# A Mamba stage with its output projection spread over the row, two ring banks, and the first convolution tap read from PSUM

**Profiler page.** How to read it: one execution, slowest core, us unless ns; L and a number is a source line. 1 busy time by engine, 2 the same in 40 slices (tenths; PEclk the granted TensorE clock), 3 DMA queues, 4 the chain that set the end, 5 groups by cost and what they waited for, 6 DMA issues and landing times. The chain is left out here.

```text
span 1964.9 us, 31691 instructions
## 1 busy us (share of the span) xinstructions
PE 1625.5 (83%) x8848; PEld 1210.4 (62%) x8849; DVE 1181.8 (60%) x2469; ACT 738.3 (38%) x1683; POOL 870.6 (44%) x1061
## 2 busy tenths in 40 slices
PE   4688988899888988889883898988998873899984
PEld 4677877787777877778762454545555873544431
DVE  4666665567666666666653899898899339200000
ACT  3555555555555555645550111111111310222221
POOL 0143233433334233442342687877887000365653
PEclk9789889898898988999896899999999555799997
DMA  4222122221222212221223312121220358244442
GB/s 162 76 87 89 34 85 98 77 98 34 86 87 87 72 59 86 87 87 45 76 87 128 116 53 54 40 54 40 53 54 19 118 203 291 49 75 76 77 75 47
DMA packets 104409, 163.20 MB, mean 83 GB/s; under 512 B 30192, under 2 KB 56816, under 8 KB 104112
## 3 DMA queue, kind: packets, MB, share of 16 engines
q1 hardware_dynamic: 90832, 134.78, 20.7%
q0 software_dynamic: 9376, 19.55, 5.6%
q10 hardware_dynamic: 4160, 8.39, 1.2%
HBM read 125.91 MB, written 35.74 MB: 82 GB/s over the span
## 5 line engine op out<-in xcount | busy, mean ns | idle before, releaser
L1204 PE MATMUL conv_whole<-kv,toep 128*128 128x512 f32 x640 | 353.4, 634 | 47.2 <-DVE prods L1144 47.1
L583 DVE SCALAR_TENSOR_TENSOR xc<-xraw,convw,xc 128x256 f32<-128x256 f32 x432 | 235.4, 602 | 206.0 <-ACT xc L429 204.3
L759 PE MATMUL ring<-xn_hi,win_hi 128*128 128x256 f32 x1088 | 328.2, 302 | 1.4 <-DVE xn_lo L571 1.4
L759 PE MATMUL ring<-xn_lo,win_hi 128*128 128x256 f32 x1088 | 314.6, 289 | 0.0
L759 PE MATMUL ring<-xn_hi,win_lo 128*128 128x256 f32 x1088 | 314.1, 289 | 0.0
L354 POOL TENSOR_TENSOR yz<-ysum,zs 128x256 f32<-128x256 f32 x128 | 94.3, 737 | 491.5 <-DVE ysum L670 491.5
L759 PEld LDWEIGHTS ring<-xn_hi,win_hi 128*128 128x128 f32 x1088 | 214.4, 197 | 21.0 <-issue 16.4
L1206 PEld LDWEIGHTS conv_half<-kv,toep 128*128 128x128 f32 x640 | 124.2, 194 | 158.0 <-issue 158.0
L759 PEld LDWEIGHTS ring<-xn_lo,win_hi 128*128 128x128 f32 x1088 | 215.3, 198 | 0.0
L759 PEld LDWEIGHTS ring<-xn_hi,win_lo 128*128 128x128 f32 x1088 | 214.1, 197 | 0.0
L463 ACT ACTIVATE mix<-mix,cum_neg 128x256 f32<-128x256 f32 (+1 forms) x512 | 182.3, 444 | 0.2
(11 more groups left out here) (243 smaller groups left out, 3355.3 us busy)
## 6 DMA issues: line engine op xcount, KB each, us to landing
mix<-sums SPq DMA_DIRECT2D x64, 768.0 KB, 6.9
xt<-in_x SPq DMA_DIRECT2D x16, 512.0 KB, 3.4
xr<-in_x SPq DMA_DIRECT2D x16, 512.0 KB, 3.4
x<-xr SPq DMA_DIRECT2D x16, 512.0 KB, 2.8
ke<-in_ctx SPq DMA_DIRECT2D x32, 256.0 KB, 3.4
x<-x ACTq DMA_DIRECT2D x4, 2048.0 KB, 20.2
toep<-padded SPq DMA_DIRECT2D x32, 256.0 KB, 3.5
xn<-xn_r SPq DMA_DIRECT2D x32, 256.0 KB, 2.0
```

The lines of the kernel that those rows point to most:

```text
L583: nc.vector.scalar_tensor_tensor(xc[:, c, :], xraw[:, c, tap:tap + SEQ], convw[:, c, tap:tap + 1], xc[:, c, :], ALU.mult, ALU.add).then_in ...
L759: mm = nc.tensor.matmul(out, l[a], r[b], start=i == 0, stop=i == len(pairs) - 1)
L1204: nc.tensor.matmul(yw[lb][:], toep[:, u, (lb - mb) * P:(lb - mb + 1) * P], kv[:, u, mb, 0:WB], start=mb == 0, stop=mb == lb)
```

**Old kernel.**

| what | value |
|---|---|
| median of 3 runs | 1968.33 us (1967.59 to 1971.39) |
| profiled execution, its time | 1966.57 us |
| profiled execution, its span | 1964.9 us |
| granted TensorE clock, whole span | 0.886 |
| TensorE busy | 1625.5 us (83%) |
| VectorE busy | 1181.8 us (60%) |
| GpSimd busy | 870.6 us (44%) |
| ScalarE busy | 738.3 us (38%) |

**Reference program.**

```python
x = x + mamba(layernorm(x))
x = x + long_conv(ctx, ctx, layernorm(x))
x = x + experts(layernorm(x))

def mamba(x):                                # 512 -> 1024 inner, 16 heads of 64, state 64
    z, xBC, dt = split(x @ W_in.T)           # 1024 | 1024 + 64 + 64 | 16
    dt  = softplus(dt + dt_bias)
    xBC = silu(conv_b + causal_conv4(xBC))   # 4 taps
    h_t = h_{t-1} * exp(dt A) + dt B x ;  y = h C + D x     # scan over 256 steps
    y   = y * silu(z)
    y   = y * rsqrt(mean(y * y) + 1e-5) * norm_w
    return y @ W_out.T
```

**Change tried.** The order of every engine's list inside a row is new. The output matmuls of product pair k follow the round of step k + 1 and accumulate in two PSUM banks of their own (`res`); the rounds share two banks instead of four. The convolved x is held in two buffers (`xc[u]`), and the loop over rows is written out twice. The first convolution tap of ScalarE reads the PSUM bank of the round where it read the padded tile. The dt columns are projected with high and low weight side by side (16 matmuls instead of 24). The decays of the last four heads of a row are taken in the first step of the next; the rsqrt of the output norm and the residual are done there too.

```diff
-        ring = [... psum_tensor(f"ring{i}", [P, 512], F32)) for i in range(4)]
+        ring = [... psum_tensor(f"ring{i}", [P, 512], F32)) for i in range(2)]
+        res = [... psum_tensor(f"res{i}", [P, 512], F32)) for i in range(2)]
...
+            def first_taps(n, r, u):          # ScalarE, called by take ahead of its copy
+                for i, c in enumerate((CT - 1,) if r == 0 else (2 * r - 2, 2 * r - 1)):
...
+                    nc.scalar.activation(tile(c, u), ring[r % 2][:, i * SEQ:(i + 1) * SEQ], ACT.Identity, bias=convb[:, c:c + 1],
+                                         scale=convw[:, c, DCONV - 1:DCONV]).then_inc(first_tap, 1)
-                    nc.scalar.activation(xc[:, c, :], xraw[:, c, DCONV - 1:DCONV - 1 + SEQ], ACT.Identity, bias=convb[:, c:c + 1],
-                                         scale=convw[:, c, DCONV - 1:DCONV]).then_inc(first_tap, 1)
...
             # ScalarE, row(n, u, ssm, ahead, load)
                     if ssm:
                         high(n, k)
                     if ahead:
+                        if k == 3:
+                            take_sums(m)
+                        if k == 0:
+                            take(m, 0, v)
+                            dt_exp(m)
+                    if ssm and k == 0:
+                        for h in range(3 * BCAST, NH):
+                            decays(n, h)
+                    if ahead:
+                        if k == 1:
+                            dt_log(m)
+                            take(m, 1, v)
+                        if k == 2:
+                            conv_silu(m, v, CT - 1)
+                            take(m, 2, v)
+                        if k == 3:
+                            conv_silu(m, v, 0, 1)
+                            take(m, 3, v)
                         if k == 4:
+                            conv_silu(m, v, 2, 3)
+                            take(m, 4, v)
                         if k == 5:
+                            conv_silu(m, v, 4, 5)
+                            z_silu(m, 5)
+                            for h in range(BCAST):
+                                decays(m, h)
                         if k == 6:
+                            for h in range(BCAST, 2 * BCAST):
+                                decays(m, h)
+                            conv_silu(m, v, 6, 7)
+                            z_silu(m, 6)
                         if k == 7:
+                            z_silu(m, 7)
                 if ahead:
+                    if load:
+                        turn_high(m + 1, 0)
+                        turn_high(m + 1, 1)
                     z_silu(m, ROUNDS - 1)
+                    for h in range(2 * BCAST, 3 * BCAST):
                         decays(m, h)
...
             # TensorE
+                if r == 0:
                     wait_for(pe, taken, ROUNDS * n)
+                elif r >= 2:
+                    pe.wait_ge(taken, ROUNDS * n + r - 1)
...
+            def row(n, u, ssm, ahead, load):
                 for k in range(KI):
                     if ssm:
                         products(n, k)
                     if ahead:
+                        if k == 3:
+                            running_sums(m)
                         if k == 4:
+                            masked(m)
+                        if k == 5:
+                            turn_x(m, v, 0)
+                            turn_x(m, v, 1)
                         round_of(m, k)
+                        if k == 7:
+                            turn_x(m, v, 2)
+                            turn_x(m, v, 3)
+                    if ssm and k > 0:
+                        out_proj(n, k - 1)
                 if ahead:
+                    round_of(m, ROUNDS - 1, load)     # turns row m + 1 between its halves
+                if ssm:
+                    squares(n)
+                    out_proj(n, KI - 1)
```

More of the change, by code:

```diff
@@ L126, in rsqrt, with rsqrt_from_variance @@
     nc.vector.wait_ge(sem, base + RSQRT_STEPS)
+def rsqrt_from_variance(nc, out, v, square, sem, base):
+    dve = nc.vector
+    steps = [lambda: dve.tensor_scalar(out.bitcast(I32), v.bitcast(I32), -0.5, float(0x5F3759DF), ALU.mult, ALU.add)]
+    steps += [lambda: dve.tensor_tensor(square, out, out, ALU.mult),
+              lambda: dve.scalar_tensor_tensor(square, square, -0.5, v, ALU.mult, ALU.mult),
+              lambda: dve.scalar_tensor_tensor(out, square, 1.5, out, ALU.add, ALU.mult)] * 3
+    for i, step in enumerate(steps):
+        dve.wait_ge(sem, base + i + 1)
+        step().then_inc(sem, 1)
+    dve.wait_ge(sem, base + RSQRT_STEPS)
 def mamba(nc, io, wt):
@@ L155, in mamba @@
         xraw = sb("xraw", [P, CT, PADT])
-        xc = sb("xc", [P, CT, SEQ])
+        xc = [sb(f"xc{u}", [P, KI, SEQ]) for u in range(2)]
+        xbc = sb("xbc", [P, SEQ])
         cmat = sb("cmat", [DSTATE, SEQ])
@@ L174, in mamba @@
         yrstd = sb("yrstd", [P, TT])
-        ring = [ctx.enter_context(nc.psum_tensor(f"ring{i}", [P, 512], F32)) for i in range(4)]
+        ring = [ctx.enter_context(nc.psum_tensor(f"ring{i}", [P, 512], F32)) for i in range(2)]
+        res = [ctx.enter_context(nc.psum_tensor(f"res{i}", [P, 512], F32)) for i in range(2)]
         tp = [ctx.enter_context(nc.psum_tensor(f"turn{i}", [P, 512], F32)) for i in range(2)]
@@ L248, in mamba, with tile @@
         TAPS = CT * (DCONV - 1)
-        DTS = 12
+        DTS = 13
         TURNS = 2 * TT
         SPLIT_X, SPLIT_Z = (1, 2), {2: 3, 4: 4}
+        def tile(c, u):
+            return xbc[:] if c == CT - 1 else xc[u][:, c, :]
         def each_row(eng, row):
[L257 to L262, removed]
+            row(-1, 1, False, True, True)
+            row(0, 0, True, True, True)
+            row(1, 1, True, True, True)
+            with eng.Fori(1, BATCH // 2 - 1) as it:
+                for u in range(2):
+                    row(2 * it + u, u, True, True, True)
+            row(BATCH - 2, 0, True, True, False)
+            row(BATCH - 1, 1, True, False, False)
         block = ctx.enter_context(nc.Block())
@@ L376, in cut, with row @@
                                             pattern=[[0, BCAST], [1, P]], channel_multiplier=-1).then_inc(cut_off, 1)
-            def row(n, ssm, ahead, load):
-                if ssm:
-                    for k in range(KI):
+            def row(n, u, ssm, ahead, load):
+                for k in range(KI):
+                    if ssm:
                         gate(n, k)
                         low(n, k)
-                if ahead:
-                    for g in range(NH // BCAST):
-                        cut(n + 1, g)
+                        if k == 0:
+                            cut(n, 3)
+                    if ahead and k in (4, 5, 7):
+                        cut(n + 1, {4: 0, 5: 1, 7: 2}[k])
             each_row(nc.gpsimd, row)
@@ L417, in z_silu, with conv_silu @@
                 wait_for(act, yz_ready, KI * (n - 1) + 2 * i + 2)
[L418 to L428, removed]
-                    nc.scalar.activation(xc[:, c, :], xraw[:, c, DCONV - 1:DCONV - 1 + SEQ], ACT.Identity, bias=convb[:, c:c + 1],
-                                         scale=convw[:, c, DCONV - 1:DCONV]).then_inc(first_tap, 1)
-            def conv_silu(n, *tiles):
+                nc.scalar.activation(zs[:, 2 * i:2 * i + 2, :].rearrange("p c t -> p (c t)"), ring[r % 2][:], ACT.Silu).then_inc(taken, 1)
+            def conv_silu(n, u, *tiles):
                 for c in tiles:
@@ L492, in split_out, with row @@
                 act.wait_ge(out_low, KI)
-            def row(n, ssm, ahead, load):
-                m = n + 1
+            def row(n, u, ssm, ahead, load):
+                m, v = n + 1, 1 - u
                 for k in range(KI):
@@ L498, in row @@
                         split_in(SPLIT_Z[k])
[L499 to L502, removed]
+                    if not ssm and k == 5:
+                        split_out()
                     if ssm:
@@ L582, in conv @@
                             dve.wait_ge(taps, TAPS * n + (DCONV - 1) * at + (tap - 1) * len(tiles) + i + 1)
-                        nc.vector.scalar_tensor_tensor(xc[:, c, :], xraw[:, c, tap:tap + SEQ], convw[:, c, tap:tap + 1],
-                                                       xc[:, c, :], ALU.mult, ALU.add).then_inc(taps, 1)
+                        nc.vector.scalar_tensor_tensor(tile(c, u), xraw[:, c, tap:tap + SEQ], convw[:, c, tap:tap + 1],
+                                                       tile(c, u), ALU.mult, ALU.add).then_inc(taps, 1)
             def dt(n, step):
@@ L693, in split_out, with row @@
                 dve.wait_ge(in_low, len(pieces))
[L695 to L698, removed]
+            def row(n, u, ssm, ahead, load):
+                m, v = n + 1, 1 - u
+                late = ssm and not (isinstance(n, int) and n == 0)
                 for k in range(KI):
                     if ssm:
-                        if k + AHEAD < KI:
-                            mixed(n, k + AHEAD)
```

(136 more changed lines are left out.)

126 lines of the change are left out of this document (58 added, 68 removed).

**Forecast.** TensorE was taken to bound the Mamba stage; rows of about 56 us instead of 62.06 save 15 x 6 = 90 us, the last row about 5 us, giving 1872 us, range 1825 to 1915 us.

**Outcome.** Change in run time: -5.8%.

The changed kernel takes 1852.72 us (median of 4 runs, 1850.45 to 1857.57), the kernel before 1967.96 us in the same comparison (1966.92 to 1971.39). The ratio is 0.9415 with a 95% interval from 0.9392 to 0.9437: 115 us less. The profiled execution has a span of 1849.9 us and a granted TensorE clock of 0.921 over the span (before 0.886).

What follows compares the result with a forecast made beforehand.

Steps and rivals of the forecast that it cites:

- TensorE sets the time, and it stops only at the turn of the row: Mamba stage, steady row of 62.06 us: TensorE busy 55.17 us, idling only at the row's turn, waits 2.4 and 4.5 us.
- Busy time of a row falls to about 51 us: TensorE in a steady row: 55.17 us scaled by granted clock 0.92 gives a 51 us floor without slow stretches.
- Both waits lose their cause: Row's turn: spread output matmuls, earlier convolution and next row's turns inside the row remove the 2.4 and 4.5 us waits.
- ScalarE's two crowded steps of 7 us each, and 3 to 4 us of waiting for the last SiLU: Near row's end: ScalarE needs about 7 us a step against 5.2 of TensorE work, so TensorE waits 3 to 4 us.
- About 1 us for the low half of the next row's input: TensorE near the row's end: a returning wait of about 1 us for the low half of the next row's input.
- Eight small matmuls fewer give 1 us at most: TensorE in each row: eight small matmuls fewer, priced at 0.14 us each, take off 1 us at most.
- The first tap from PSUM is worth no TensorE time: ScalarE's first convolution tap: reading it from PSUM saves a wait of VectorE, not TensorE time.
- Last row, 5 us: Last batch row: its output projection now overlaps its products, saving about 5 us.
- 15 x 6 = 90: Steady rows: each becomes about 56 us, so 15 of them save 6 us each, 90 us in all.
- The strongest way to be slower: Two-bank ring and in-order ScalarE and GpSimd queues: four of eight steps wait 2 us; row 63 us, 1985 us; slower 0.07.

**Why the prediction was right in its direction and mechanism, and 19 us too high.**

The forecast was 1872 us, between 1825 and 1915; the measured time is 1852.72 us. The main cause of the 115 us is that TensorE, which sets the length of a batch row, no longer stops for long where one row passes into the next. Between the squares (the small matmuls that sum y * y, once a row) eight steady rows went from 498.33 to 441.66 us, 7.1 us a row, and 13 rows from 809.6 to 716.5 us, which is 93 us of the 115. 3.6 us a row are idle time and 3.5 us are busy time; of the latter 0.9 us are eight small matmuls fewer and some 2.6 us are clock, which rose from 0.91 to 0.98. A pause of 3.4 us a row put into the changed kernel by itself took the kernel from 1852.7 to 1931.5 us and the clock of a steady row from 0.98 to 0.92, with busy time up by 3.2 us a row. So a wait of that length can bring such a loss of clock. Not all of the 2.6 us is traced to the waits, though. Of the 56.7 us that TensorE was busy at half clock in eight rows before the change, 36.2 us lay around the waits and 20.5 us behind the 24 small matmuls of dt. With 24 of them put back into the changed kernel, such stretches followed them in four rows of eight, and the busy time rose by 0.3 us a row more than their own.

Point by point:

- **TensorE sets the time, and it stops only at the turn of the row.** Right. The two waits of 2.4 us (low half of yz) and 4.5 us (SiLU of the last convolution tiles) are 0 and 1.9 us after the change.
- **Busy time of a row falls to about 51 us** (55.17 us scaled by the clock of 0.92). Near: 51.70 us on the mean, 50.98 us in a row with clock 1.00. The scaling itself takes off too much, because part of the half clock fell into the waits: of the 88.7 us at half clock in eight rows TensorE worked in 56.7, so without it a row would have 55.2 - 3.5 = 51.7 us. The eight small matmuls fewer take off 0.9 us more, which meets the row at full clock.
- **Both waits lose their cause because the output is spread and because the convolution is early.** The two are not separate. The earlier convolution alone, put into the kernel before, gave 57 us (1911.5 us). But in the changed kernel the last convolution can go back two steps, with the turns of x (the matmuls that transpose it) behind the ninth round, and it then takes 1833.0 us, 20 us less. Its last SiLU is done 1.2 us later in the row, but the turns start 2.4 us later and no longer wait. So the spread output matmuls cover a late convolution, and it is the early place in TensorE's queue that makes the turns wait.
- **ScalarE's two crowded steps of 7 us each, and 3 to 4 us of waiting for the last SiLU.** Right in the mechanism, mis-sized: 1.9 us. The count of table loads held (three to five a row). The decays were priced at 4 x (0.50 + 0.39) = 3.6 us from the mean durations of single instructions, but in the trace these overlap, and the eight take 2.89 us in the timeline. The two steps, from high half to high half, are 6.3 us (507.85 to 514.18) and 5.9 us (to 520.09).
- **About 1 us for the low half of the next row's input.** Missed in place: TensorE did not wait for it in the steady rows. It waited instead for dt ahead of the running sums (0.9 us a row) and for the mask (0.7 us), which the forecast did not have. These 1.6 us happen to be about what the wait for the SiLU fell short of its forecast, so that the row came out near 56 us owes something to luck.
- **Eight small matmuls fewer give 1 us at most.** Right in size (8 x 0.11 = 0.9 us), but little of it arrives. With the 24 small matmuls back, busy time rose by 1.17 us a row, 0.3 us of it clock, and waiting fell by 0.90 us; the kernel took 1857.9 us, not to be told from 1852.7 us by the intervals.
- **The first tap from PSUM is worth no TensorE time.** Right within a few microseconds: with the tap from the padded tile the kernel took 1854.6 us, against 1852.7.
- **Last row, 5 us.** Too little. Between the squares of rows 13 and 14 the time fell from 58.38 to 49.76 us, between those of 14 and 15 from 39.19 to 32.51 us, and some 4 us more came behind them. There the projections that filled TensorE's time are missing, and the output matmuls stand in the gaps between the product pairs.

The 19 us are thus mostly steady rows that saved 7.1 us each where 6 was forecast, and the rest is the end of the stage: up to the squares of row 14 the changed kernel is ahead by 104 us where 15 x 6 = 90 was forecast, and behind them it gains 11 us more where 5 was forecast. The strongest way to be slower, ring and queues chaining up to 63 us a row, did not come: with two ring banks TensorE's weight loads waited 0.5 us in all in eight rows for a bank that ScalarE had still to empty.

The Trainium skill ("TensorE: Matmul & The Clock Gate", "Part 1: The HAM clock gate") says that TensorE runs at 1.2 GHz when idle and at 2.4 GHz when kept busy. The traces agree on the two levels: in the kernel before, a granted clock of 0.50 (1.2 GHz) stands between stretches at 1.00 (2.4 GHz). They also show the lower one on an engine that is busy: from 531.20 to 534.10 us TensorE works without a gap, and its last wait lies 20 us back.

```profile
516.62:530.00 13.38, 13.38 (x85) 11.29 (x83) 10.85 (x23) 9.26 (x27) 0.72 (x1) 1.00 0.22 78
...
531.20:534.10 2.90, 2.90 (x15) 2.87 (x14) 2.74 (x7) 0.65 (x2) 0.13 (x1) 0.50 0.00 0
534.10:566.00 31.90, 30.44 (x249) 26.93 (x247) 18.73 (x52) 16.48 (x39) 13.81 (x20) 1.00 0.34 116
```

**What to carry to other kernels.**

When the engine that sets the time waits in one place, look at what it does in the steps around it, and put late-needed work behind that place rather than make the producer earlier: spreading the output matmuls over the row and letting the turns come later (1833 us) beat the early convolution. Price a TensorE wait of three microseconds or so at nearly twice its length, since it can also cost clock (a pause of 3.4 us cost 3.2 us more of busy time). Idle time in short pieces was cheaper: 3.5 us idle went with 51.7 us busy, and 3.4 us in one piece with 55.5 us, of which 0.9 us are the eight small matmuls more and a part is the half clock behind them. Take the price of a series on ScalarE from its timeline, not from the mean duration of one times their number.

**What the runs showed of the hardware that was not expected.**

**A low clock inside back-to-back matmuls.** In the kernel before, TensorE waits 2.4 and 4.5 us between 502 and 511 us and is at full clock from 516.62 to 530.00; but the granted clock is 0.50 between 531.20 and 534.10 us, with no wait of TensorE ahead for 20 us. What stands right ahead are the 24 small matmuls of 16 columns (527.60 to 530.35). Six of eight rows of that kernel have such a stretch there, and all eight with the earlier convolution alone; the changed kernel, with 16 small matmuls, has none there, and with 24 again it has one in four of eight rows, as long as before the change. Why they come in some rows and not in others is open.

**Rows alternate.** In the changed kernel the distance between squares is 54.4 us in one row and 55.5 to 57.3 us in the next. VectorE begins each second row of the window late, with no releaser; the first product of such a row in the changed kernel, from VectorE's timeline, and then the waits of the eight rows:

```profile
530.54 0.48 DVE L713 SCALAR_TENSOR_TENSOR ysum<-xc,dcol,ypair 128x256 f32<-128x256 f32 x1 [2.53 <-issue]
```

```profile
DVE ysum L713 <- issue: 10.1, 4, 2.7
```

Four times in eight rows, once for each pass of the loop, whose body holds two batch rows. The wait for dt is 1.5 us in those rows and 0.4 us in the others. The trace also shows what VectorE most likely waits for. In these eight rows a queue that carries instructions moves 40 packets:

```profile
q14 instruction: 40, 0.33, 0.3%
```

The eight rows of the kernel before, whose loop body holds one batch row, have none. The four late starts of VectorE are at 420.49, 530.54, 642.12 and 751.98 us, and one such packet lands at 420.16, 530.54, 642.02 and 751.95 us. So the longer loop body seems to be fetched anew in each pass, and the rows in which that happens are 1.7 us longer on the mean (56.0 against 54.4 us), 0.8 us a row over all. The profile does not say for which engine a packet is, and no run took the loop apart, so this stays inferred.

**Table loads are as short as they look.** The Trainium skill ("ScalarE: Activation LUTs", "What ACT_TABLE_LOAD costs") gives about 1283 ns for the load and about 1380 ns for a drain with each switch. The load agrees (1283 ns), but the drain does not show here: the SiLU ahead of it ends at 509.66, the load starts at 509.69 and the first decay at 510.98, so the switch costs 1.3 us in all, and the same holds for each of the 80 loads of the stage.
